# Self attention: row and first maximum ahead of a block's scores, and four loops written out

## The chip, the cores and the metric

The kernel runs on one core of a Trainium2 chip. The metric is device time in microseconds (us) of one execution, the median of the runs shown. A profiled execution gives the trace; every instruction time here comes from it. TensorE (PE, with PEld its weight loads), VectorE (DVE), ScalarE (ACT), GpSimd (POOL) and the DMA queue of SyncE (SP) run side by side and wait for each other through semaphores.

## What is computed

The input x is (2, 48, 48, 512): two images of 2304 tokens with 512 channels, in float32. Two layers, each `x = x + f(groupnorm(x))`:

```
layer 0:  qkv = x @ W_qkv + b_qkv            # heads of 32 channels, 8 + 8
          x_na   = softmax over a 7x7 window of (q k + rpb) times v   # first half
          x_self = softmax over all 2304 tokens of (q k) times v      # second half
          out = concat(x_na, x_self) @ W_proj + b_proj
layer 1:  q, k, v = x @ Wq, x @ Wk, x @ Wv   # 8 heads of 64 channels
          att = q k / 8 + time bias + particle bias, causal in time
          out = (softmax(att) @ v) @ Wo
```

## The kernel before

Five engine programs are written by hand, each with its own instruction stream and explicit semaphore waits. All five run the same list of phases (`run_phases`), with a barrier (`phase_end`, lines 434 to 439) after each: load, norm, then for each group of heads a projection and its attention, then the output projection; then the same for layer 1. The image loop (`B` = 2) is a loop on the engines (`Fori`). So are, inside it, the loops over groups: 2 for neighbourhood attention ("na"), 2 for self attention, 4 for causal attention. Inside `na` there is one more `Fori`, over the two pairs of heads of a group, on TensorE, VectorE and ScalarE.

**Self attention** (`selfa`, `self_item`). A group has 4 heads, taken in pairs. A unit is 384 queries of one pair; there are `UNITS` = 12 units per group. Scores are computed transposed, keys on the partitions: for each unit there are `NT` = 18 key tiles of 128, and for each tile two score matmuls (one per head) into one of two PSUM buffers `ST`. ScalarE takes the exponential of both in one instruction (L1116) into a ring of five buffers, and the products with the values (`pv`) collect the output of the unit in one bank. `scores(n)` waits for the exponential of tile n - 2. Scores and products go in blocks of `PB` = 3 tiles: three pairs of scores, then the products of the three tiles of the block before.

The softmax needs each query's maximum before its scores, so that of the *next* unit is computed beside the current one, by items that TensorE and VectorE go through in the same order: five "max" items (scores of 128 queries against all keys, in chunks; VectorE reduces each, L1364), a small reduction over the five (MM, L1369), and a "row" item, in which TensorE transposes the 128 maxima into a row (L881) and VectorE copies it into the operand of the coming scores (QS, L1351). "out" transposes a unit's output (L886), and VectorE divides it (L1356, L1359). The items take turns in three PSUM banks (`AM`): an item's matmul waits for VectorE to be done with the item three before it. The order is written out by hand in `BESIDE`: in block k of a unit, tile by tile,

```python
steps += [([("row", k - 1)] if k else []) + m[0:2], m[2:4], m[4:5] + ([("out", None)] if k == 1 else [])]
```

each list behind its tile's scores. The last row of a unit comes behind the products of its last block (`behind`). The first unit has no unit before it; its items (`AHEAD`) are spread over the matmuls that compute the values in the projection phase, two per token tile (`values`).

Of the kernel before, what the change touches and what calls it, by code (L numbers as in the profile page):

```python
# [44 lines left out]
NT = T // P  # L45
# [7 lines left out]
H0 = P // D0  # L53
G0 = 2
# [22 lines left out]
G1 = 4  # L77
# [39 lines left out]
def beside_blocks():  # L117


    steps = []  # L120
    for k in range(NT // PB):
        m = [("max", NC0 * k + i) for i in range(NC0)]
        steps += [([("row", k - 1)] if k else []) + m[0:2], m[2:4], m[4:5] + ([("out", None)] if k == 1 else [])]
    return steps


# [3 lines left out]
assert len(BESIDE) == NT  # L130


def beside(u, p):

    return [(kind, u - 1 if kind == "out" else u + 1, n) for kind, n in BESIDE[p]
            if (u > 0 if kind == "out" else u + 1 < UNITS)]


def behind(u, p):

    return [(LAST_ROW[0], u + 1, LAST_ROW[1])] if p == NT - 1 and u + 1 < UNITS else []

AHEAD = [(kind, 0, n) for p in BESIDE + [[LAST_ROW]] for kind, n in p if kind != "out"]
AHEAD_AT = [AHEAD[2 * t:2 * t + 2] for t in range(NT)]
RING_AT = {}
for _item in AHEAD + [i for u in range(UNITS) for p in range(NT) for i in beside(u, p) + behind(u, p)]\
        + [("out", UNITS - 1, None)]:
    RING_AT[_item] = len(RING_AT)  # L150
ITEMS = len(RING_AT)

# [93 lines left out]
def build(nc, a):  # L246
    ctx = ExitStack()
    with ctx:
# [193 lines left out]
        def run_phases(eng, setup, load, norm, proj, na, selfa, causal, outp, final):  # L442

            setup()
            phase_end(eng, 1)
            with eng.Fori(0, B) as b:
                ph = b * PH + 1
                load(b)
                phase_end(eng, ph + 1)
                norm(b, 0)  # L450
                phase_end(eng, ph + 2)
                with eng.Fori(0, G0) as g:
                    proj("na", b, g)
                    phase_end(eng, ph + g * 2 + 3)
                    na(b, g)
                    phase_end(eng, ph + g * 2 + 4)
                with eng.Fori(0, G0) as g:
                    proj("self", b, g)
                    phase_end(eng, ph + g * 2 + (3 + 2 * G0))
                    selfa(b, g)  # L460
                    phase_end(eng, ph + g * 2 + (4 + 2 * G0))
                outp(b, 0)
                phase_end(eng, ph + (3 + 4 * G0))
                norm(b, 1)
                phase_end(eng, ph + (4 + 4 * G0))
                with eng.Fori(0, G1) as g:
                    proj("causal", b, g)
                    phase_end(eng, ph + g * 2 + (5 + 4 * G0))
                    causal(b, g)
                    phase_end(eng, ph + g * 2 + (6 + 4 * G0))  # L470
                outp(b, 1)
                phase_end(eng, ph + (5 + 4 * G0 + 2 * G1))
                final(b)
                phase_end(eng, ph + (6 + 4 * G0 + 2 * G1))
# [263 lines left out]
        def _(pe):  # L738
# [70 lines left out]

            def na(b, g):  # L810
                n0 = b * (G0 * H0 * NT) + g * (H0 * NT)
                with pe.Fori(0, H0 // 2) as hp:
                    m0 = n0 + hp * (2 * NT)
                    total = 2 * NT

                    def scores(n, base=0):
                        slot, (t, cw, cls, lo, nb) = (n // NT) % 2, NA_TILES[n % NT]
                        if n % NT == 0:
                            pe.wait_ge(s_stk[slot], stk_base("na", b, g) + hp * STK_NA + STK_NA)

                        pe.wait_ge(n_ad, m0 + (CREDIT + n - RING + 1))
                        keys = KST[:, slot, :].rearrange("p (r c) -> p r c", c=HW)[
                            :, lo * BR:(lo + nb) * BR, COL0[cw]:COL0[cw] + BW]
                        bank = SC[:, (n % RING) * 512:(n % RING) * 512 + nb * BAND]
                        mm(bank, QS[:, slot, t * P:(t + 1) * P], keys, start=True, stop=True)\
                            .then_inc(n_sc, 1)

                    def pv(n):
                        t, cw, cls, lo, nb = NA_TILES[n % NT]
                        if n == 0:  # L830
                            pe.wait_ge(s_vb, (b * G0 + g + 1) * (CW * BR * 16))
                        pe.wait_ge(n_ev, m0 + (n + 1))
                        pe.wait_ge(n_nr, m0 + (CREDIT + n - 1))
                        for k in range(nb):
                            last = mm(OV_NA[n % 2], PT[0:BAND, n % 2, k * P:(k + 1) * P],
                                      Vb[0:BAND, cw * NB + lo + k, :],
                                      start=(k == 0), stop=(k == nb - 1))
                        last.then_inc(n_pv, 1)

                    for n in range(RING - 1):  # L840
                        scores(n)
                    for n in range(total):
                        if n + RING - 1 < total:
                            scores(n + RING - 1)
                        pe.wait_ge(n_ex, m0 + (n + 1))
                        nb = NA_TILES[n % NT][4]
                        for k in range(nb):
                            last = nc.tensor.transpose(TP[0:BAND, n % 2, k * P:(k + 1) * P],  # L848
                                                       Pb[:, (n % 4) * 512 + k * BAND:(n % 4) * 512 + (k + 1) * BAND],
                                                       ident[:, :])  # L850
                        last.then_inc(n_tp, 1)
                        if n >= 1:
                            pv(n - 1)
                    pv(total - 1)
# [35 lines left out]
            def selfa(b, g):  # L890
                gi = b * G0 + g
                u0 = gi * UNITS

                i0 = gi * ITEMS

                def scores(n):

                    u, t = n // NT, n % NT
                    pe.wait_ge(f_ex, u0 * NT + (CREDIT + n - 1))
                    for e in range(2):  # L900
                        if t == 0:

                            pe.wait_ge(f_cm, i0 + (CREDIT + RING_AT["row", u, (e + 1) * UT - 1] + 1))
                        last = mm(ST[:, n % 2, e, 0:CH], KEYS[u // NCH * 2 + e][:, t * P:(t + 1) * P],
                                  QUERIES[:, u % 3, e, :], start=True, stop=True)
                    last.then_inc(f_st, 1)

                def pv(n):

                    u, t = n // NT, n % NT  # L910
                    if t == 0:
                        pe.wait_ge(f_uc, u0 + (CREDIT + u))
                    pe.wait_ge(f_ex, u0 * NT + (CREDIT + n + 1))
                    for e in range(2):
                        last = mm(OU[VW * e:VW * e + VW, :], VX[:, t, (u // NCH * 2 + e) * VS:(u // NCH * 2 + e) * VS + VW],
                                  PP[n % PRING][:, e, :], start=(t == 0), stop=(t == NT - 1))
                    last.then_inc(f_pv, 1)

                for n0 in range(0, UNITS * NT, PB):
                    for n in range(n0, n0 + PB):  # L920
                        scores(n)
                        for it in beside(n // NT, n % NT):
                            self_item(gi, *it)
                    for n in range(n0 - PB, n0) if n0 else ():
                        pv(n)
                    for it in behind((n0 + PB - 1) // NT, (n0 + PB - 1) % NT):
                        self_item(gi, *it)
                for n in range(UNITS * NT - PB, UNITS * NT):
                    pv(n)
                self_item(gi, "out", UNITS - 1, None)  # L930
# [91 lines left out]
        def _(act):  # L1022
# [56 lines left out]

            def na(b, g):  # L1080
                n0 = b * (G0 * H0 * NT) + g * (H0 * NT)
                with act.Fori(0, H0 // 2) as hp:
                    m0 = n0 + hp * (2 * NT)

                    def copy(n):
# [92 lines left out]
        def _(dve):  # L1178
# [126 lines left out]

            def na(b, g):
                n0 = b * (G0 * H0 * NT) + g * (H0 * NT)
                with dve.Fori(0, H0 // 2) as hp:
                    m0 = n0 + hp * (2 * NT)
                    k0 = (b * (G0 * H0) + g * H0 + hp * 2) * NTAB  # L1310

# [59 lines left out]

            def selfa(b, g):
                for n in range(UNITS * NT):
                    for it in beside(n // NT, n % NT) + behind(n // NT, n % NT):
                        self_item(b, g, *it)
                self_item(b, g, "out", UNITS - 1, None)

# [186 lines left out]
```

## Time and profile before

| | |
|---|---|
| median of 3 runs | 4979.59 us (4971.06 to 4979.63) |
| profiled execution | 4978.75 us, its span 4977.0 us |
| TensorE matmuls / weight loads busy | 92% / 68% of the span |
| VectorE, ScalarE, GpSimd busy | 47%, 44%, 7% |
| mean granted clock of TensorE | 0.970 of 2.4 GHz |

Busy time of matmuls counts from the start of one to its modelled end, and several are under way at a time. The start of a weight load (PEld) therefore tells better when TensorE goes on. In a timeline row the bracket is the idle time of that engine before it and what ended it. "issue" is time for which the profile shows no releaser.

### The profile page before, as it was taken

How to read it: one execution, taken by the hardware profiler on the slowest of the kernel's cores; microseconds unless marked ns; L12 is line 12 of the kernel's file. 1: busy time of each engine (PE TensorE's matmuls, PEld its weight loads, DVE VectorE, ACT ScalarE, POOL GpSimd, SP SyncE). 2: the span in 40 equal slices, each digit the busy share in tenths (PEclk: the TensorE clock that was granted, in tenths of full speed). 3: DMA queues.
4: the chain of work that ended last, by engine and by line, in shares of the span. 5: the costliest groups of instructions: out<-in, count | busy, mean ns of one | idle time of the engine just before them, and what ended most of it. 6: DMA issues, size and time to landing. Idle time of an engine off the chain costs nothing.

```text
span 4977.0 us, 82848 instructions
## 1 busy us (share of the span) xinstructions
PE 4573.7 (92%) x27056; PEld 3405.2 (68%) x27056; DVE 2318.0 (47%) x5894; ACT 2212.5 (44%) x3966; POOL 339.4 (7%) x364
## 2 busy tenths in 40 slices
PE   3899999999989999999968899999998999999998
PEld 2778555555568787878748775545554887878786
DVE  3545665566344343434236456636663333334342
ACT  0545454355335353535316445543552453535352
POOL 0323000000000000000004220000000000000000
PEclk7999999999999999999989999999999999999999
DMA  3532000200130202020153510001002202020202
GB/s 133 113 89 59 14 11 6 47 12 8 36 95 1 46 1 46 1 46 1 34 167 74 113 43 11 10 12 40 13 6 85 45 1 45 1 46 1 46 1 77
DMA packets 87810, 203.62 MB, mean 41 GB/s; under 512 B 13640, under 2 KB 60616, under 8 KB 76112
## 3 DMA queue, kind: packets, MB, share of 16 engines
q1 hardware_dynamic: 87376, 198.20, 15.7%
q8 instruction: 228, 3.74, 0.3%
q14 instruction: 206, 1.69, 0.1%
HBM read 59.44 MB, written 34.91 MB: 19 GB/s over the span
## 4 chain that ended last, share of the span: by engine, by line
PE 85%; DVE 6%; issue 4%; ACT 2%; DMA 2%; DVEq 1%; SPq 1%; ACTq 0%; POOLq 0%
PE SC L740 39%; PE OV L740 31%; PE TP L960 7%; PE TP L740 3%; DVE cmax L1364 3%; PE TP L848 3%; DVE QS L1351 1%; PE TP L881 1%; PE TP L989 1%; DVEq L439 1%; ACT PT L1139 1%; DMA QS<-QL 0%; PE TP L763 0%; PE TP L886 0%; DMA res_d<-XN 0%
## 5 line engine op out<-in xcount | busy, mean ns | idle before, releaser
L740 PE MATMUL OV<-VC,PT 128*128 128x129 f32 (+2 forms) x5856 | 828.9, 279 | 4.6 <-DVE YT L1399 2.2
L740 PEld LDWEIGHTS OV<-VC,PT 128*128 128x128 f32 (+2 forms) x5856 | 741.6, 191 | 60.9 <-DVE YT L1399 23.1
L1385 DVE TENSOR_REDUCE cmax<-SC 128x1 f32<-128x512 f32 (+7 forms) x848 | 496.2, 593 | 609.1 <-PE SC L740 604.1
L1132 ACT ACTIVATE Pb<-SC,nmax 128x512 f32<-128x512 f32 (+7 forms) x848 | 505.9, 609 | 306.5 <-PE TP L960 247.6
L740 PE MATMUL SC<-KST,QS 128*128 128x512 f32 (+8 forms) x1384 | 584.7, 426 | 55.0 <-DMA QS<-QL 37.7
L1139 ACT ACTIVATE PT<-TP 128x512 f32<-128x512 f32 (+2 forms) x848 | 455.5, 539 | 397.1 <-PE OV L740 370.0
L1116 ACT ACTIVATE Pb<-SC 128x768 f32<-128x768 f32 x520 | 421.1, 811 | 406.1 <-PE OV L740 213.6
L740 PE MATMUL SC<-XN,Wg 128*128 128x384 f32 x1536 | 524.4, 505 | 63.4 <-issue 39.9
L1364 DVE TENSOR_REDUCE cmax<-TP 128x1 f32<-128x512 f32 (+1 forms) x952 | 563.2, 622 | 24.8 <-PE TP L740 18.9
L740 PEld LDWEIGHTS SC<-XN,Wg 128*128 128x128 f32 x1536 | 302.9, 198 | 277.7 <-issue 88.7
L960 PE MATMUL TP<-ident,Pb 128*128 128x128 f32 (+2 forms) x2928 | 456.3, 276 | 20.6 <-ACT PT L1139 18.6
L1116 ACT ACTIVATE PX<-SC 128x768 f32<-128x768 f32 x344 | 278.2, 811 | 271.1 <-PE OV L740 142.3
L740 PE MATMUL OV<-Pb,VX 128*64 128x384 f32 x2080 | 393.2, 494 | 0.0
L960 PEld LDWEIGHTS TP<-ident,Pb 128*128 128x128 f32 (+2 forms) x2928 | 334.1, 138 | 83.9 <-issue 34.4
L740 PEld LDWEIGHTS SC<-KST,QS 128*128 128x128 f32 (+1 forms) x1384 | 264.7, 192 | 117.5 <-issue 50.8
L1364 DVE TENSOR_REDUCE cmax<-SC 128x1 f32<-128x512 f32 x488 | 314.0, 643 | 37.6 <-PE SC L740 34.8
L740 PE MATMUL SC<-KH,QL 128*128 128x512 f32 (+7 forms) x848 | 300.9, 355 | 0.0
L740 PE MATMUL SC<-KG,qoh 128*128 128x512 f32 (+7 forms) x848 | 300.1, 354 | 0.0
L740 PE MATMUL OV<-PX,VX 128*64 128x384 f32 x1376 | 266.4, 494 | 0.0
L1450 POOL TENSOR_SCALAR Wg<-Wg 128x512 f32<-128x512 f32 x16 | 23.9, 1493 | 3480.9 <-DVEq L439 3480.9
L740 PE MATMUL SC<-yT,Wo 128*128 128x384 f32 x768 | 252.5, 488 | 0.0
L740 PE MATMUL SC<-QS,KST 128*128 128x384 f32 x864 | 241.5, 357 | 7.0 <-DVE QS L1351 4.0
(136 smaller groups left out, 5762.4 us busy)
## 6 DMA issues: line engine op xcount, KB each, us to landing
res<-res_d SPq DMA_DIRECT2D x96, 192.0 KB, 2.3
QS<-QH SPq DMA_DIRECT2D x32, 576.0 KB, 5.9
KST<-KH SPq DMA_DIRECT2D x48, 288.0 KB, 4.8
Wg<-in_wgrp SPq DMA_DIRECT2D x17, 768.0 KB, 7.2
KST<-KL SPq DMA_DIRECT2D x40, 288.0 KB, 4.6
YT<-in_x SPq DMA_DIRECT2D x6, 1536.0 KB, 10.7
res_d<-XN SPq DMA_DIRECT2D x6, 1536.0 KB, 5.7
QS<-QH SPq DMA_DIRECT2D x32, 288.0 KB, 5.4
```

The source lines that it names most:

```text
L439: eng.drain().then_inc(s_bar, 1)
L740: return nc.tensor.matmul(*args, skip_group_check=True, **kw)
L848: last = nc.tensor.transpose(TP[0:BAND, n % 2, k * P:(k + 1) * P], Pb[:, (n % 4) * 512 + k * BAND:(n % 4) * 512 + (k + 1) * BAND], ident[: ...
L881: last = nc.tensor.transpose(bank[0:D0, 0:P], MM[:, n % 2, :].bitcast(F32), ident[:, :])
L960: last = nc.tensor.transpose(TP[0:r, at % 2, k:k + P], Pb[:, p:p + r], ident[:, :])
L989: last = nc.tensor.transpose(TP[:, n % 2, k * P:(k + 1) * P], YT[:, n, k * P:(k + 1) * P], ident[:, :])
L1116: nc.scalar.activation(PP[n % PRING], ST[:, n % 2, :, 0:CH], ACT.Exp).then_inc(f_ex, 1)
L1132: nc.scalar.activation(Pb[:, p], SC[:, p], ACT.Exp, bias=nmax[:, n % RING:n % RING + 1])\
L1139: nc.scalar.activation(PT[:, at % 2, 0:w], TP[:, at % 2, 0:w], ACT.Copy).then_inc(c_ev, 1)
L1351: nc.vector.tensor_copy(QUERIES[3 * D0:4 * D0, u % 3, e, i * P:(i + 1) * P], bank[0:D0, 0:P]).then_inc(f_cm, 1)
L1364: nc.vector.tensor_reduce(cmax[:, m + c:m + c + 1], bank[:, 0:SELF_CHUNKS[c][1]], AX.X, ALU.max).then_inc(f_cm, 1)
L1385: nc.vector.tensor_reduce(cmax[:, m + c:m + c + 1], SC[:, o:o + L1_CHUNKS[n % NT][c][1]], AX.X, ALU.max).then_inc(c_cm, 1)
```

## The change

In a block of the self attention, the row of the block before and the first maximum now come in front of the first pair of scores (side 0); the other four maxima and the output transposes stay where they were (side 1). On TensorE alone the place of the items against scores and products changes; VectorE goes through the same items in the same order. The items of the first unit (`ahead`) get an order of their own: a block's row comes behind the first three maxima of the next block, not ahead of them. And the group loops of all three attentions on all engines, and the head-pair loop of `na` on TensorE, ScalarE and VectorE, become Python loops, so that every pass has instructions of its own. The image loop stays.

```diff
 def beside_blocks():
     steps = []
     for k in range(NT // PB):
         m = [("max", NC0 * k + i) for i in range(NC0)]
-        steps += [([("row", k - 1)] if k else []) + m[0:2], m[2:4], m[4:5] + ([("out", None)] if k == 1 else [])]
+        out = [("out", None)] if k == 1 else []
+        steps += [(([("row", k - 1)] if k else []) + m[0:1], m[1:2]), ([], m[2:4]), ([], m[4:5] + out)]
     return steps
...
-def beside(u, p):
+def beside(u, p, side):
-    return [(kind, u - 1 if kind == "out" else u + 1, n) for kind, n in BESIDE[p]
+    return [(kind, u - 1 if kind == "out" else u + 1, n) for kind, n in BESIDE[p][side]
             if (u > 0 if kind == "out" else u + 1 < UNITS)]
...
-AHEAD = [(kind, 0, n) for p in BESIDE + [[LAST_ROW]] for kind, n in p if kind != "out"]
+def ahead():
+    items = []
+    for k in range(2 * UT):
+        m = [("max", 0, NC0 * k + i) for i in range(NC0)]
+        items += m[0:3] + ([("row", 0, k - 1)] if k else []) + m[3:]
+    return items + [("row", 0, 2 * UT - 1)]
+AHEAD = ahead()
 AHEAD_AT = [AHEAD[2 * t:2 * t + 2] for t in range(NT)]
...
-                with eng.Fori(0, G0) as g:
+                for g in range(G0):
                     proj("na", b, g)
...
-                with eng.Fori(0, G0) as g:
+                for g in range(G0):
                     proj("self", b, g)
...
-                with eng.Fori(0, G1) as g:
+                for g in range(G1):
                     proj("causal", b, g)
...
-                with pe.Fori(0, H0 // 2) as hp:
+                for hp in range(H0 // 2):
...
                     for n in range(n0, n0 + PB):
+                        for it in beside(n // NT, n % NT, 0):
+                            self_item(gi, *it)
                         scores(n)
-                        for it in beside(n // NT, n % NT):
+                        for it in beside(n // NT, n % NT, 1):
                             self_item(gi, *it)
...
-                with act.Fori(0, H0 // 2) as hp:
+                for hp in range(H0 // 2):
...
-                with dve.Fori(0, H0 // 2) as hp:
+                for hp in range(H0 // 2):
...
                 for n in range(UNITS * NT):
-                    for it in beside(n // NT, n % NT) + behind(n // NT, n % NT):
+                    u, p = n // NT, n % NT
+                    for it in beside(u, p, 0) + beside(u, p, 1) + behind(u, p):
                         self_item(b, g, *it)
```

## Rows read from the trace of the kernel before

**Rows 1.** Window: length, busy us (instructions) of PE, PEld, DVE, ACT, POOL; clock, DMA.

```profile
545.00:866.00 321.00, 310.69 (x1560) 172.15 (x1560) 197.84 (x436) 162.98 (x206) 0.00 (x0) 1.00 0.03 8
```

**Rows 2.** Timeline of one self attention block: start, length, engine, what, idle time before.

```profile
558.38 0.20 PEld L740 LDWEIGHTS OV<-PX,VX 128*64 128x64 f32 x4
...
560.46 0.30 PEld L740 LDWEIGHTS SC<-QS,KST 128*128 128x128 f32 x2 [0.60 <-ACT PX L1116]
...
560.75 0.10 PEld L881 LDWEIGHTS SC<-ident,MM 128*32 128x32 f32 x1
...
561.20 1.74 ACT L1116 ACTIVATE Pb<-SC 128x768 f32<-128x768 f32 x2 [1.09 <-PE SC L740]
561.23 0.28 DVE L1351 CAST QS<-SC 32x128 fp32r<-32x128 f32 x1 [1.50 <-PE SC L881]
561.27 0.42 PEld L740 LDWEIGHTS SC<-QS,KST 128*128 128x128 f32 x2
...
562.29 0.19 PEld L740 LDWEIGHTS TP<-KST,QS 96*128 96x128 f32 x1 [0.42 <-DVE cmax L1364]
...
563.20 0.20 PEld L740 LDWEIGHTS OV<-Pb,VX 128*64 128x64 f32 x4
```

**Rows 3.** Timeline of a block of the last unit, with no items beside it.

```profile
849.44 0.19 PEld L740 LDWEIGHTS SC<-QS 128*128 128x128 f32 x1 [0.60 <-ACT PX L1116]
...
850.18 0.81 ACT L1116 ACTIVATE PX<-SC 128x768 f32<-128x768 f32 x1 [1.10 <-PE SC L740]
...
851.04 0.19 PEld L740 LDWEIGHTS SC<-QS 128*128 128x128 f32 x1 [0.95 <-ACT PX L1116]
...
851.59 0.20 PEld L740 LDWEIGHTS OV<-Pb,VX 128*64 128x64 f32 x4 [0.25 <-issue]
```

**Rows 4.** Timeline: a row behind a unit's products, and the block with output transposes.

```profile
570.10 0.09 PEld L881 LDWEIGHTS SC<-ident,MM 128*32 128x32 f32 x1 [0.60 <-issue]
...
570.43 0.28 DVE L1351 CAST QS<-SC 32x128 fp32r<-32x128 f32 x1 [1.06 <-PE SC L881]
...
573.14 0.20 PEld L740 LDWEIGHTS OV<-PX,VX 128*64 128x64 f32 x4
...
576.00 0.28 DVE L1351 CAST QS<-SC 32x128 fp32r<-32x128 f32 x1 [1.50 <-PE SC L881]
...
578.25 0.31 PEld L886 LDWEIGHTS SC<-ident,PT 128*128 128x128 f32 x3 [0.41 <-DVE cmax L1364]
...
578.72 0.20 PEld L740 LDWEIGHTS OV<-Pb,VX 128*64 128x64 f32 x4 [0.17 <-issue]
```

**Rows 5.** Window and waits (total, times, longest) of one stretch with first maxima.

```profile
483.90:512.40 28.50, 23.04 (x171) 20.66 (x170) 20.41 (x44) 2.77 (x5) 0.00 (x0) 1.00 0.36 77
...
PE TP L881 <- DVE MM L1369: 4.7, 6, 0.8
```

**Rows 6.** Waits over the whole span: total, times, longest.

```profile
PE SC L740 <- issue: 39.9, 8, 5.4
```

**Rows 7.** Chain in order of time: first and last of four head-pair pieces.

```profile
219.03 5.36 issue
...
2850.19 5.43 issue
```

**Rows 8.** Timeline: first matmuls of a self projection behind na.

```profile
451.50 2.84 PE L740 MATMUL SC<-XN,Wg 128*128 128x384 f32 x8 [1.38 <-DVEq L439]
```

**Rows 9.** Windows: four self projections (first, last, sum), then six causal (first, sum).

```profile
451.50:483.85 32.35, 32.35 (x106) 19.58 (x107) 7.27 (x12) 7.18 (x13) 10.28 (x7) 1.00 0.34 71
...
3333.35:3368.40 35.05, 35.05 (x106) 20.92 (x107) 7.28 (x12) 7.19 (x13) 6.93 (x4) 0.92 0.31 64
sum 133.84, PE 133.84 PEld 80.56 DVE 29.09 ACT 28.72 POOL 35.20; mean PE 33.46 PEld 20.14 DVE 7.27 ACT 7.18 POOL 8.80
...
1651.02:1688.30 37.28, 37.28 (x130) 23.32 (x131) 11.82 (x19) 5.89 (x12) 2.43 (x2) 0.93 0.32 68
...
sum 224.65, PE 224.64 PEld 140.16 DVE 71.99 ACT 36.64 POOL 14.77; mean PE 37.44 PEld 23.36 DVE 12.00 ACT 6.11 POOL 2.46
```

More of the change, by code:

```diff
@@ L141, in behind @@
     return [(LAST_ROW[0], u + 1, LAST_ROW[1])] if p == NT - 1 and u + 1 < UNITS else []
-AHEAD = [(kind, 0, n) for p in BESIDE + [[LAST_ROW]] for kind, n in p if kind != "out"]
+def ahead():
[5 more added lines that the diff above has]
+AHEAD = ahead()
 AHEAD_AT = [AHEAD[2 * t:2 * t + 2] for t in range(NT)]
 RING_AT = {}
-for _item in AHEAD + [i for u in range(UNITS) for p in range(NT) for i in beside(u, p) + behind(u, p)]\
-        + [("out", UNITS - 1, None)]:
+for _item in AHEAD + [i for u in range(UNITS) for p in range(NT)
+                      for i in beside(u, p, 0) + beside(u, p, 1) + behind(u, p)] + [("out", UNITS - 1, None)]:
     RING_AT[_item] = len(RING_AT)
```

## Prediction

> **What bounds the kernel now.** I read the page first: TensorE is by far the busiest engine, and most of the chain that ended last is its own work. So I looked for the places where TensorE waits in the stages that the diff touches, and for what ends each wait: the order of time of a block, the waits, the chain, and windows with the granted clock.
>
> The self attention stage runs in blocks of three key tiles: three pairs of score matmuls, the five maxima and the transposed maximum ("row") of the next unit between them, then the products of the three tiles before. One block lasts 563.20 - 558.38 = 4.82 us, product to product [rows 2]. Inside it the fourth maximum (562.29) waits 0.42 us for VectorE. Read backwards: VectorE starts its copy of the row at 561.23, after 1.50 us with nothing to do, since the row goes to TensorE (560.75) only behind the first score pair (560.46). So the chain is products, scores, row, copy, first reduction, fourth maximum: VectorE starts late, and TensorE waits for it later.
>
> In the stretch of the projection that computes the first unit's maxima, TensorE is busy for 23.04 of 28.50 us; of the rest, 4.7 us are six waits of a row for the small reduction in front of it [rows 5].
>
> At the ends of the written loops, eight projections start after 39.9 us of idle TensorE that nothing in the profile releases (two self, six causal), and the head-pair loop of the neighbourhood attention ("na") has four such pieces in the chain that ended last, 5.36 + 3.70 + 4.31 + 5.43 = 18.8 us [rows 6, 7].
>
> **Self attention, ordinary block.** Nothing is added or removed; row and first maximum move in front of the first scores, on TensorE alone. VectorE's order of items stays, and no DMA moves. SP's query loads wait on finished score tiles as before.
>
> VectorE gains: the row is loaded straight after the products, and where that already happens (between units) the copy starts 570.43 - 570.10 = 0.33 us behind it [rows 4]. Now it starts 561.23 - 560.46 = 0.77 us after the products. So the first reduction is 0.44 us earlier, more than the 0.42 us wait, which goes.
>
> What is late next: the third score pair needs the first pair's exponential, for there are two score buffers. Before, row, two maxima and a second pair lay between them; now row and first maximum don't. The last unit, which has no maxima beside it, shows this wait bare [rows 3]: load of the first pair 849.44, exponential 850.18 (0.81 long), load of the third pair 851.04, which is 0.05 after the exponential's end; products 851.59, another 0.55 later. The new block is this chain with row and one maximum ahead of it. From row load to an exponential I have one row: row at 560.75, two maxima, the second pair, and its exponential at 561.20 + 1.74 - 0.81 = 562.13, so 1.38 us [rows 2]. That holds one maximum more than the new order, and a row that waits behind running scores. Row and two maxima lie between the loads at 560.75 and 561.27, so a maximum is a little under half of 0.52: 0.24. The row's wait is what its copy comes later than between units: 561.23 - 560.75 = 0.48 against 0.33 [rows 2, 4], so 0.15. 1.38 - 0.24 - 0.15 is 0.99; I take 1.0. Bounds are 0.74 (both moved items free, as in the bare pair) and 1.38 (nothing saved).
>
> Sum: 1.0 + 0.81 + 0.05 puts the third load at 1.86; 0.55 to the products, plus 0.13 for the last, half-width maximum: 2.54; the products last 560.46 - 558.38 = 2.08. Block: 4.62, against 4.82: 0.20 gained. With the bounds 4.36 and 5.00.
>
> **Blocks with an output transposition.** One block in each of units 1 to 10 carries the output transposes of the unit before. It lasts 578.72 - 573.14 = 5.58; its transposes wait for the third reduction (578.25), 2.25 after the copy of the row starts (576.00) [rows 4]. With the copy at 0.33 they start at 2.58, the products 0.47 later, and the block is 2.58 + 0.47 + 2.08 = 5.13: 0.45 gained.
>
> Per group and image, 66 blocks have maxima beside them: 10 x 0.45 + 56 x 0.20 = 15.7. Four of these: **63 us**. Bounds: with ordinary blocks of 4.36, 4 x (4.5 + 56 x 0.46) = 121 gained; with 5.00, 4 x (4.5 - 56 x 0.18) = 22 lost. Blocks between units are counted as ordinary ones.
>
> **First maxima in the projection.** Three maxima now go between a block's small reduction and its row. Five of the six waits are covered by them, and the last stays: 5/6 of 4.7 is 3.9, and 5/6 of all the idle time, 28.50 - 23.04 = 5.46, is 4.5 [rows 5]. VectorE is busy for 20.41 us there, so the shortened stretch of about 24 us still holds it. Four times 4.2: **17 us** (bounds 0 and 18).
>
> **Loops written out.** A forward step from one stage to the next, na to self projection, shows 1.38 us of idle TensorE, a barrier [rows 8]. The eight looped steps have 4.99 us on average [rows 6]. What goes is 39.9 - 8 x 1.38 = **29 us**. For the head-pair loop the four pieces go, since the following head's scores are already in their banks by then: **19 us**. Per-instruction cost: the waits keep a register in either form, since the image loop remains, so I price that at nothing (a few us either way).
>
> The Trainium skill (Runtime: NRT & Kernel Launch, Instruction fetch mechanics) says that a taken branch whose target lies outside a small window of instructions stalls on a fetch, while straight code is streamed. By it both terms go entirely, as taken, and by its opposite (rival D) neither does; the trace agrees with it in that the forward step has no such gap [rows 8].
>
> **The clock behind the loop ends.** After a forward step the self projection takes 32.35 us at full granted clock (1.00, 2.4 GHz), in both images; after the looped steps the same work takes longer, 35.05 in the worse one at a mean clock of 0.92, so that a part of it ran at the lower level, 1.2 GHz. All four take 133.84, so 4.4 are lost [rows 9]. The six causal projections that follow a loop end take 224.65 / 6 = 37.44 us at 0.92 to 0.93; 37.44 x 0.927 is 34.7 at full clock, so 2.7 each, 16 together. If the idle time shrinks from 5 to 1.4 us, the clock should stay, as it does behind the forward step. I take the 16 and half of the 4.4 (its last transposes wait on a copy, which thins TensorE's work before the barrier): **18 us** (bounds 0 and 21).
>
> **Sum.** 63 + 17 + 29 + 19 + 18 = 146. The profiled execution took 4978.75 us (span 4977.0); the median shown is 0.84 above it. 4978.75 - 146 = **4833 us**, a span near 4831.
>
> **Rivals.**
> A. *The exponential's wait eats the whole move.* If the row-to-exponential time is 1.2 instead of 1.0, the ordinary block is 4.82 again and 224 x 0.20 = 45 are missing: 4878. For: 1.38 is the only complete row. Against: it holds a maximum that is no longer there.
> B. *Matmul busy time is right.* TensorE is busy 310.69 of 321 us in the stage [rows 1]: if that is work, four stages can give back 4 x 10.3 = 41 us, not 63, and the time is 4855. Against: inside the block the loads stand still for 0.42 us at one place alone [rows 2], and over the stage they are busy 172.15 of the 321 us. The Trainium skill (Trainium Kernel Development and Optimization, Performance Expectations) calls matmul busy time a bad measure because matmuls are pipelined; by that rule the limit of 41 falls and the 63 stand; the trace agrees as far as the loads show it.
> C. *The clock still falls at each step*: 4833 + 18 = 4851.
> D. *Straight code stalls as the loop did*, the fetch only being moved: loops and clock give nothing, 4833 + 66 = 4899. Against: first passes of the same code, before any branch, show no such gap; the forward step is one.
> E. *Slower.* The third score pair is late by so much that the blocks lose more than all else gives. Place: row-to-exponential time. The other terms give 83, so over 224 blocks the loss must exceed 93 for a measurable slowdown, 0.42 each: block over 5.24, that time over 1.62. At 1.7 (block 5.32, 0.50 lost in each, 112 in all, and nothing from the output blocks) it gives 4978.75 - 83 + 112 = 5008. The 1.38 row, with more in it, speaks against.
> F. *TensorE without the exponential's wait*: the block falls to 4.36 (the 0.74 bound). 4833 - (121 - 63) = 4775.
>
> **How the numbers follow.** Forecast (4808 to 4848): 0.52; C and B, near it: 0.18; A: 0.10; D: 0.07; F: 0.08; E: 0.02; smaller or mixed gains that come out within 0.2% (10 us, what a measurement of this kernel can tell): 0.03. The range has to take in A and D and may leave out F and E: 4800 to 4900. Faster 0.95, same 0.03, slower 0.02.
>
> **What would show it.** Block 4.62 and output block 5.13 in the stage; the fourth maximum no longer waiting for VectorE; the third score load waiting for ScalarE, 0.05 behind its end; VectorE's idle time ahead of the row's copy shorter by some 0.4. Row waits in the projection down from six to one. No unreleased idle at eight projections and at four head-pair steps; causal projections 34.7 long at 1.00. Wrong would be: a block of 4.8 or more with the wait at the third scores (A, E), or gaps of 4 us left in straight code (D).

## The result and the profile after

The changed kernel takes **4799.11 us** (median of 4 runs, 4795.00 to 4800.28) against 4975.33 us of the kernel before (4 runs beside it): ratio 0.9645, 95% interval 0.9628 to 0.9661, so it is faster by 176 us. The forecast was 4833, with a range from 4800; the time lies 0.9 us below that range. The profiled execution takes 4799.25 us, its span 4797.5, the mean granted clock is 0.978.

A line of the changed kernel is 10 to 13 lines further down: L740 is now L750, L881 is L891, L1116 is L1128, L1351 is L1363, L1364 is L1376, L439 is L449; in the kernels of the experiments they are shifted by a few lines.

First the block of the self attention, in the timeline of the changed kernel; it answers to [rows 2].

```profile
543.51 0.20 PEld L750 LDWEIGHTS OV<-Pb,VX 128*64 128x64 f32 x4 [0.19 <-ACT Pb L1128]
...
545.60 0.09 PEld L891 LDWEIGHTS SC<-ident,MM 128*32 128x32 f32 x1 [0.60 <-issue]
...
545.92 0.28 DVE L1363 CAST QS<-SC 32x128 fp32r<-32x128 f32 x1 [1.27 <-PE SC L891]
...
546.58 1.51 ACT L1128 ACTIVATE PX<-SC 128x768 f32<-128x768 f32 x2 [1.35 <-PE SC L750]
...
546.98 0.19 PEld L750 LDWEIGHTS TP<-KST,QS 96*128 96x128 f32 x1
...
547.45 0.30 PEld L750 LDWEIGHTS SC<-QS,KST 128*128 128x128 f32 x2 [0.28 <-ACT PX L1128]
...
548.12 0.20 PEld L750 LDWEIGHTS OV<-Pb,VX 128*64 128x64 f32 x4 [0.20 <-ACT PX L1128]
```

The block lasts 548.12 - 543.51 = 4.61 us (before 4.82). The row's copy starts 0.32 behind the row. The fourth maximum (546.98) has no bracket: its wait for VectorE is gone. The third scores (547.45) wait instead, for the exponential that starts at 546.58 and, at 0.81 each, ends at 547.39, 0.06 before.

Second the stages: windows from one barrier to the next, of which only the sum over all of a kind is shown (length, then busy us of PE, PEld, DVE, ACT, POOL). In the kernel before, in this order: four self attentions; four self projections; the six causal projections behind another causal group; four neighbourhood attentions; eight causal attentions.

```profile
sum 1430.86, PE 1377.99 PEld 763.93 DVE 882.64 ACT 721.22 POOL 0.00; mean PE 344.50 PEld 190.98 DVE 220.66 ACT 180.31 POOL 0.00
sum 259.03, PE 227.47 PEld 164.59 DVE 112.53 ACT 39.82 POOL 41.41; mean PE 56.87 PEld 41.15 DVE 28.13 ACT 9.95 POOL 10.35
sum 321.44, PE 291.54 PEld 205.94 DVE 83.17 ACT 50.24 POOL 33.92; mean PE 48.59 PEld 34.32 DVE 13.86 ACT 8.37 POOL 5.65
sum 508.75, PE 442.13 PEld 420.27 DVE 307.33 ACT 338.91 POOL 212.10; mean PE 110.53 PEld 105.07 DVE 76.83 ACT 84.73 POOL 53.02
sum 1645.44, PE 1604.93 PEld 1425.76 DVE 665.56 ACT 923.22 POOL 34.46; mean PE 200.62 PEld 178.22 DVE 83.19 ACT 115.40 POOL 4.31
```

The same five of the changed kernel:

```profile
sum 1363.59, PE 1337.14 PEld 755.95 DVE 886.40 ACT 692.90 POOL 0.00; mean PE 334.28 PEld 188.99 DVE 221.60 ACT 173.23 POOL 0.00
sum 226.43, PE 219.75 PEld 161.94 DVE 114.13 ACT 39.76 POOL 41.40; mean PE 54.94 PEld 40.49 DVE 28.53 ACT 9.94 POOL 10.35
sum 280.81, PE 275.68 PEld 198.24 DVE 83.16 ACT 42.48 POOL 48.89; mean PE 45.95 PEld 33.04 DVE 13.86 ACT 7.08 POOL 8.15
sum 480.06, PE 434.47 PEld 413.54 DVE 307.45 ACT 345.69 POOL 211.52; mean PE 108.62 PEld 103.38 DVE 76.86 ACT 86.42 POOL 52.88
sum 1634.99, PE 1597.99 PEld 1423.67 DVE 667.59 ACT 925.75 POOL 34.44; mean PE 199.75 PEld 177.96 DVE 83.45 ACT 115.72 POOL 4.30
```

The differences are 67.3, 32.6, 40.6, 28.7 and 10.5 us, together 179.6; the two profiled executions differ by 179.5, so all other stages together give nothing.

Third what was waited for. The group of the projections' matmuls in the kernel before and in the changed one, with the idle time of TensorE ahead of it:

```profile
L740 PE MATMUL SC<-XN,Wg 128*128 128x384 f32 x1536 | 524.4, 505 | 63.4 <-issue 39.9 <-DVEq L439 23.6
```

```profile
L750 PE MATMUL SC<-XN,Wg 128*128 128x384 f32 x1536 | 503.8, 490 | 30.4 <-DVEq L449 30.4
```

The 39.9 us of [rows 6] are gone, 33.0 of the 63.4 net. In the stretch with the first maxima, the waits of a row have shrunk from six, 4.7 us [rows 5], to one (waits: total, times, longest):

```profile
PE TP L891 <- DVE MM L1381: 0.8, 1, 0.8
```

And the clock: the first of six causal projections, and the worse self projection of [rows 9], over the lengths that they should have at full clock (length, busy, clock, DMA).

```profile
1583.41:1618.11 34.70, 34.70 (x131) 21.98 (x131) 12.47 (x19) 6.01 (x13) 7.97 (x4) 1.00 0.36 76
```

```profile
3202.69:3235.04 32.35, 32.35 (x108) 19.54 (x108) 7.52 (x14) 7.17 (x13) 10.17 (x7) 1.00 0.35 72
```

Both stand at 1.00 and hold 131 and 108 matmuls, where the longer windows of [rows 9] hold 130 and 106.

### The profile page after: what moved, and what is told of

Read it like the earlier page. It is cut to its first block, busy times and chain, and to the rows that moved or that the text cites. A ratio compares the mean times of both kernels' runs of the same rounds, so it can differ in the third digit from the quotient of the medians.

```text
span 4797.5 us, 81766 instructions
## 1 busy us (share of the span) xinstructions
PE 4493.2 (94%) x27056; PEld 3376.5 (70%) x27056; DVE 2324.7 (48%) x5894; ACT 2177.7 (45%) x3958; POOL 358.7 (7%) x364
## 4 chain that ended last, share of the span: by engine, by line
PE 91%; DVE 2%; ACT 2%; DMA 2%; issue 1%; SPq 1%; DVEq 1%; ACTq 0%; POOLq 0%
PE SC L750 43%; PE OV L750 32%; PE TP L972 7%; PE TP L750 4%; PE TP L858 3%; PE TP L891 1%; PE TP L1001 1%; DVEq L449 1%; ACT PT L1151 1%; DMA QS<-QL 0%; PE TP L773 0%; PE SC L891 0%; DMA res_d<-XN 0%; PE TP L896 0%; DMA YT<-in_x 0%
## 5 line engine op out<-in xcount | busy, mean ns | idle before, releaser
L750 PE MATMUL OV<-VC,PT 128*128 128x129 f32 (+2 forms) x5856 | 826.5, 279 | 1.2 <-DVE YT L1412 0.5
L750 PEld LDWEIGHTS OV<-VC,PT 128*128 128x128 f32 (+2 forms) x5856 | 740.5, 190 | 54.0 <-DVE YT L1412 15.2
L750 PE MATMUL SC<-KST,QS 128*128 128x512 f32 (+8 forms) x1384 | 579.5, 422 | 54.9 <-DMA QS<-QL 37.1
L1128 ACT ACTIVATE Pb<-SC 128x768 f32<-128x768 f32 x520 | 408.7, 809 | 381.1 <-PE SC L750 209.7
L1376 DVE TENSOR_REDUCE cmax<-TP 128x1 f32<-128x512 f32 (+1 forms) x952 | 564.4, 622 | 10.0 <-PE TP L750 2.7
L750 PE MATMUL SC<-XN,Wg 128*128 128x384 f32 x1536 | 503.8, 490 | 30.4 <-DVEq L449 30.4
L750 PEld LDWEIGHTS SC<-XN,Wg 128*128 128x128 f32 x1536 | 292.8, 191 | 234.2 <-issue 36.8
L750 PE MATMUL OV<-Pb,VX 128*64 128x384 f32 x2080 | 393.2, 494 | 0.0
L1128 ACT ACTIVATE PX<-SC 128x768 f32<-128x768 f32 x344 | 272.2, 809 | 257.0 <-PE SC L750 143.7
L750 PEld LDWEIGHTS SC<-KST,QS 128*128 128x128 f32 (+1 forms) x1384 | 263.8, 192 | 94.7 <-issue 29.5
L1376 DVE TENSOR_REDUCE cmax<-SC 128x1 f32<-128x512 f32 x488 | 314.3, 644 | 10.1 <-PE SC L750 3.4
L750 PE MATMUL SC<-KH,QL 128*128 128x512 f32 (+7 forms) x848 | 300.5, 354 | 0.0
L750 PE MATMUL SC<-KG,qoh 128*128 128x512 f32 (+7 forms) x848 | 300.0, 354 | 0.0
L1463 POOL TENSOR_SCALAR Wg<-Wg 128x512 f32<-128x512 f32 x16 | 43.8, 2740 | 3369.1 <-DVEq L449 3369.1
L750 PE MATMUL OV<-PX,VX 128*64 128x384 f32 x1376 | 266.4, 494 | 0.0
L750 PE MATMUL SC<-yT,Wo 128*128 128x384 f32 x768 | 252.5, 488 | 0.0
L750 PEld LDWEIGHTS OV<-Pb,VX 128*64 128x64 f32 x2080 | 134.1, 136 | 158.2 <-issue 133.3
```

The lines of the kernel that those rows point to most:

```text
L750: return nc.tensor.matmul(*args, skip_group_check=True, **kw)
L1128: nc.scalar.activation(PP[n % PRING], ST[:, n % 2, :, 0:CH], ACT.Exp).then_inc(f_ex, 1)
L1376: nc.vector.tensor_reduce(cmax[:, m + c:m + c + 1], bank[:, 0:SELF_CHUNKS[c][1]], AX.X, ALU.max).then_inc(f_cm, 1)
L1463: nc.gpsimd.tensor_scalar(q, q, scale, None, ALU.mult).then_inc(s_ws, 1)
```

## The experiments

The theory after the result: the block is bound by the exponential as forecast, the loop ends are each engine's own standstill behind a branch, and what the forecast lacks lies in two stages that it priced too low or at nothing, neighbourhood and causal attention. The rivals were that the two halves of the change need each other, that another engine's standstill takes TensorE's place, and that VectorE's address arithmetic, not the clock, slowed the second pair of heads. Ratios are against the kernel before, run beside each.

### Order alone (e1_order)

All loops back, the order of the change kept (for all three group loops, and for `hp`):

```diff
-                for g in range(G0):
+                with eng.Fori(0, G0) as g:
```

> The new order of the items alone (blocks and first maxima); all loops stay loops. Theory, the parts add: the four self attention stages give the 67 us and the four self projections the 21 us by which these stages differ between the two kernels, so about 88 us less than before, near 4888 us, with blocks of 4.60, 4.84 and 5.14 us. Rival, the parts don't add: with the loops kept, the self projections show the same idle TensorE and low clock at their start, and the order gives less than 80 us or more than 95 us.

Measured: 4895.15 us, ratio 0.9839 (0.9822 to 0.9855). Self attentions, then self projections:

```profile
sum 1365.78, PE 1340.30 PEld 758.14 DVE 886.58 ACT 693.22 POOL 0.00; mean PE 335.08 PEld 189.54 DVE 221.64 ACT 173.31 POOL 0.00
```

```profile
sum 239.98, PE 223.40 PEld 163.37 DVE 114.25 ACT 39.75 POOL 41.38; mean PE 55.85 PEld 40.84 DVE 28.56 ACT 9.94 POOL 10.35
```

That is 65.1 and 19.0 us less than before, 84 together, and 81.5 by the medians. The rival, under 80 or over 95, falls.

### Loops alone (e2_loops)

The kernel before, with all `Fori` but the image loop turned into `range`, and `BESIDE` as it was.

> The four loops written out alone; the order of the items as before. Theory, the parts add: 12 us in the self projections, 41 us in the causal projections, 29 us in the neighbourhood attention and 10 us in the causal attention, as these stages differ between the two kernels: about 92 us less than before, near 4884 us, and self attention blocks of 4.82, 5.12 and 5.58 us. Rival: neighbourhood and causal attention gain by something else than the loops; then it is 66 us (what the prediction put down for loops and clock), near 4909 us.

Measured: 4885.45 us, ratio 0.9819 (0.9802 to 0.9835). The six causal projections are those of the changed kernel, and the self projections give 259.03 - 247.66 = 11.4:

```profile
sum 280.83, PE 275.71 PEld 198.27 DVE 83.16 ACT 42.46 POOL 48.88; mean PE 45.95 PEld 33.04 DVE 13.86 ACT 7.08 POOL 8.15
```

```profile
sum 247.66, PE 224.96 PEld 162.73 DVE 112.56 ACT 39.76 POOL 41.39; mean PE 56.24 PEld 40.68 DVE 28.14 ACT 9.94 POOL 10.35
```

So the loops are worth about 91 us, 25 more than the 66 that the forecast gave them, and neither half needs the other: by the medians the order gave 81.5 and the loops 91.2, together 172.8 of the 176.2, so the parts add to within 4 us.

### Only the head-pair loop written out (e3_hp)

```diff
-                with pe.Fori(0, H0 // 2) as hp:
+                for hp in range(H0 // 2):
```

(The same for `act` and `dve`; the group loops stay.)

> Only the head-pair loop of the neighbourhood attention written out (TensorE, ScalarE, VectorE); the group loops stay, so the outputs' column still comes from a register on VectorE. Both theories take the idle stretch at four steps away, 20.6 us between the last tile of one pair and the first of the next. Theory clock: the 36 tiles of the second pair were slower before (48.4 to 49.8 us, after 47.0) because the clock fell behind the idle stretch; they are faster here too, 28.7 us in all, near 4947 us. Theory register: they were slower because VectorE computed the output's address in front of each output; they stay at 48 us or more, and the gain is 20 to 22 us, near 4954 us.

Measured: 4960.73 us, ratio 0.9966 (0.9954 to 0.9979). The neighbourhood attention stages are almost those of the changed kernel, 482.85 us against 480.06. First the standstill between the two pairs of heads in the kernel before:

```profile
225.03 0.43 DVE L1331 CUSTOM_DVE_ANT_0 Pb<-SC,tab 128x264 f32<-128x264 f32 x1 [5.91 <-issue]
...
226.36 0.87 PE L848 MATMUL TP<-ident,Pb 128*88 128x128 f32 x3 [7.00 <-ACT Pb L1095]
```

It is VectorE that stands still there, 4.25 to 5.98 us in the four passes, with nothing that releases it. TensorE has gone on to the next head's first scores without a pause and then waits 5.4 to 7.1 us for what VectorE starts; in this kernel and in the changed one it waits 1.2 to 1.3. Then the first 10 us of the second pair of heads, in the kernel before, the changed one and this one (length, busy times, granted clock, DMA); of the four in each the first, and of this kernel the first two:

```profile
225.03:235.03 10.00, 8.67 (x50) 8.28 (x51) 5.42 (x25) 6.25 (x17) 3.91 (x6) 0.62 0.06 14
```

```profile
223.99:233.99 10.00, 8.74 (x74) 8.36 (x75) 7.33 (x35) 8.23 (x23) 5.52 (x8) 1.00 0.62 146
```

```profile
216.40:226.40 10.00, 8.92 (x76) 8.55 (x76) 7.25 (x34) 8.51 (x23) 5.75 (x8) 1.00 0.60 143
387.42:397.42 10.00, 8.93 (x62) 8.52 (x63) 5.94 (x28) 7.10 (x20) 4.97 (x7) 0.83 0.60 143
```

Before, the four stand at 0.62 to 0.77 and TensorE gets through 50 to 62 matmuls; with the loop written out, three of four stand at 1.00 with 76. The fourth stands at 0.83 with 62, though TensorE was idle for the same 1.32 us ahead of it; why stays open, and with it the stage gave 25.9 us, not the 28.7 of the clock theory. The register of the output's address is still there: VectorE is idle for 42.0 us ahead of these outputs, against 48.1 before and 10.1 in the changed kernel. So the clock theory holds for this stage, and the register theory (20 to 22 us) does not: behind the idle stretch TensorE ran at a mixture of its two levels, 1.2 and 2.4 GHz.

The time as a whole missed both forecasts, by a wait that neither had. This kernel's waits have ten unreleased starts of a projection, where before there are eight [rows 6]:

```profile
PE SC L740 <- issue: 52.0, 10, 6.5
```

The two new ones are the second neighbourhood projections: their stages take 50.0 and 48.4 us instead of 45.0 and 43.4. Writing out the inner loop put a second pass into the body of the outer loop, and that loop's end, free on TensorE before, now costs 5 us each time.

### TensorE's group loops alone (e4_pe)

```diff
-                with eng.Fori(0, G1) as g:
...
+                for loop in groups(eng, G1, eng is nc.tensor):
+                    with loop as g:
...
+        def groups(eng, n, out):
...
+            if out:
+                return [contextlib.nullcontext(g) for g in range(n)]
+            return [eng.Fori(0, n)]
```

> The three group loops written out in TensorE's program alone; all other engines, the head-pair loop and the order as before. Theory, TensorE's own branch is what the eight projections wait for: they start as in the changed kernel and give 40 us (causal) and 10 to 12 us (self), near 4924 us; the causal attention stages stay as they were, since the address register is VectorE's. Rival, ScalarE and VectorE, which stand still for 2.5 and 2.8 us behind the same branch, become the limit: each projection gives 1 to 2 us and the clock stays low, 10 to 20 us in all, near 4960 us.

Measured: 4925.09 us, ratio 0.9895 (0.9879 to 0.9912). No projection starts after an unreleased wait of TensorE any more. The causal projections, then two of the waits that remain:

```profile
sum 281.51, PE 275.70 PEld 198.26 DVE 82.06 ACT 50.16 POOL 33.91; mean PE 45.95 PEld 33.04 DVE 13.68 ACT 8.36 POOL 5.65
```

```profile
ACT L1065 <- issue: 26.3, 6, 4.5
...
DVE KG L513 <- issue: 21.1, 6, 3.8
```

ScalarE and VectorE still stand still at six loop ends, 4.4 and 3.5 us each, but the projections take 281.51 us against 280.81: 0.7 in all. TensorE's own branch was the price, and the rival falls.

### VectorE's causal loop kept (e5_dve)

The changed kernel, `groups(eng, G1, eng is not nc.vector)` for the causal groups.

> The changed kernel, but VectorE alone keeps the loop over the causal groups. Theory register: the causal attention stages gained their 10 us because VectorE no longer computes the output's address from the group's register in front of each output; they lose it again here, 1643 to 1645 us for the eight instead of 1635, and the projections stay at 46.8 us, since TensorE's branch is gone: about 4809 us. Rival: the 10 us came with the other engines' loops; the stages stay near 1635 us and the time near 4799 us. Second rival: VectorE's own 2.8 us behind its branch also delay the projections; then those are 48 us or more and the time is 4815 us or more.

Measured: 4806.48 us, ratio 0.9668 (0.9652 to 0.9684). First the output instruction of the causal attention in the kernel before, the changed one and this one (busy, mean ns, idle time of VectorE ahead of it), then the eight stages of this one:

```profile
L1399 DVE TENSOR_SCALAR YT<-OV,rden 128x64 f32 x288 | 81.7, 284 | 42.1 <-DVE rden L1397 2.5
```

```profile
L1412 DVE TENSOR_SCALAR YT<-OV,rden 128x64 f32<-128x64 f32 x288 | 81.7, 284 | 10.1
```

```profile
L1421 DVE TENSOR_SCALAR YT<-OV,rden 128x64 f32 x288 | 81.8, 284 | 42.1 <-DVE rden L1419 2.5
```

```profile
sum 1640.46, PE 1600.15 PEld 1421.83 DVE 665.73 ACT 925.70 POOL 34.43; mean PE 200.02 PEld 177.73 DVE 83.22 ACT 115.71 POOL 4.30
```

With the group in a register, VectorE stands still 32 us longer, 0.11 in front of each of 288 outputs. TensorE, which waits for the output's bank, is 5.5 us later over eight stages. That is half of the 10.5. Of the rest, some 3 us are three stages of the kernel before that stand at a clock of 0.99 and are about 1 us longer each; this kernel has none. Some 2 us stay unexplained. The second rival falls: the projections take 46.91 us each, against 46.80.

### Which chain binds the block: two maxima ahead, or the row alone (e7_two, e8_row)

```diff
-        steps += [(([("row", k - 1)] if k else []) + m[0:1], m[1:2]), ([], m[2:4]), ([], m[4:5] + out)]
+        steps += [(([("row", k - 1)] if k else []) + m[0:2], []), ([], m[2:4]), ([], m[4:5] + out)]
```

```diff
+        steps += [(([("row", k - 1)] if k else []), m[0:2]), ([], m[2:4]), ([], m[4:5] + out)]
```

> The changed kernel, but with the first two maxima ahead of the first scores instead of one. Theory, the ordinary block is the chain row, maximum, first scores, exponential, third scores: the second maximum delays the exponential by some 0.2 us, blocks of 4.80, and 224 of them cost 45 us: near 4845 us. Rival, the exponential's chain has slack behind another limit: blocks of 4.60 and 4799 us.

> The changed kernel, but with the row alone ahead of the first scores, the first maximum behind them. Theory, two chains bind the block nearly alike: the exponential is some 0.2 us earlier, but VectorE's first reduction starts some 0.45 us later, so the fourth maximum waits for it again and the third scores stand behind it: blocks of about 4.75, 34 us slower, near 4833 us. Rival, only the exponential binds: blocks of 4.40 and about 45 us faster, near 4754 us.

Measured: two maxima ahead 4834.86 us, ratio 0.9725 (0.9709 to 0.9741); the row alone 4836.90, ratio 0.9726 (0.9710 to 0.9742). Timeline of a block with two maxima ahead:

```profile
547.69 0.09 PEld L891 LDWEIGHTS SC<-ident,MM 128*32 128x32 f32 x1 [0.60 <-issue]
...
548.91 1.51 ACT L1128 ACTIVATE Pb<-SC 128x768 f32<-128x768 f32 x2 [1.58 <-PE SC L750]
...
549.77 0.30 PEld L750 LDWEIGHTS SC<-QS,KST 128*128 128x128 f32 x2 [0.51 <-ACT Pb L1128]
```

From row to exponential it is 1.22 instead of 0.98, the third scores follow 0.05 behind the exponential's end (549.72), and the block grows by nearly the same, 0.22, to 4.83. So the exponential binds the changed kernel's block. The output block stayed at 5.16, and the block between units at 4.84, which is why it cost 36 us and not 45. With the row alone ahead:

```profile
564.20 0.09 PEld L891 LDWEIGHTS TP<-ident,MM 128*32 128x32 f32 x1 [0.60 <-issue]
...
564.95 1.62 ACT L1128 ACTIVATE Pb<-SC 128x768 f32<-128x768 f32 x2 [1.12 <-PE SC L750]
565.11 0.69 DVE L1376 TENSOR_REDUCE cmax<-TP 128x1 f32<-128x512 f32 x1 [0.30 <-PE TP L750]
...
565.85 0.19 PEld L750 LDWEIGHTS TP<-KST,QS 96*128 96x128 f32 x1 [0.34 <-DVE cmax L1376]
565.96 0.19 PEld L750 LDWEIGHTS SC<-QS,KST 128*128 128x128 f32 x1
```

The exponential starts 0.75 behind the row, but the fourth maximum waits for VectorE again (0.34), and the third scores stand behind it, 0.20 after the exponential's end: block 4.65, output block 5.41, and the block between units 5.12, as long as in the kernel before. Both chains bind, and the order of the change is near the point where they are equal. My 4.75 for the ordinary block was too high. That the total, 38 us, came near the 34 expected was luck: by these lengths some 23 us lie in the output blocks (0.27 each) and the blocks between units (0.28 each), which the expectation did not price.

### Products in the place of the wait (e6_fill)

```diff
                     for n in range(n0, n0 + PB):
...
+                        if n0 and n == n0 + PB - 1:
+                            pv(n0 - PB)
                         scores(n)
...
-                    for n in range(n0 - PB, n0) if n0 else ():
+                    for n in range(n0 - PB + 1, n0) if n0 else ():
```

> The changed kernel, but in each block the products of the first tile of the block before come ahead of the third scores. Theory, the third scores' wait for the exponential (0.28 us in an ordinary block, 0.95 in a block of the last unit) is open time that products can fill: ordinary blocks 4.32 instead of 4.60, output blocks about 4.5 instead of 5.14, blocks of the last unit about 3.6 instead of 4.23; 26 us in each of four stages, near 4695 us. Rival, TensorE's matmuls are the limit of the block (93% busy), and the products only move: blocks of 4.55 to 4.60 and a time within 10 us of 4799.

Measured: 4815.49 us, ratio 0.9685 (0.9669 to 0.9701): slower than the changed kernel by 16. Both theories fall. The block lasts 563.29 - 558.54 = 4.75:

```profile
558.54 0.09 PEld L891 LDWEIGHTS TP<-ident,MM 128*32 128x32 f32 x1 [0.60 <-issue]
...
559.52 1.51 ACT L1130 ACTIVATE Pb<-SC 128x768 f32<-128x768 f32 x2 [1.55 <-PE SC L750]
...
560.39 0.20 PEld L750 LDWEIGHTS OV<-Pb,VX 128*64 128x64 f32 x4 [0.29 <-ACT Pb L1130]
561.19 0.30 PEld L750 LDWEIGHTS SC<-QS,KST 128*128 128x128 f32 x2 [0.60 <-ACT Pb L1130]
...
561.85 0.20 PEld L750 LDWEIGHTS OV<-PX,VX 128*64 128x64 f32 x4 [0.19 <-issue]
...
563.29 0.09 PEld L891 LDWEIGHTS TP<-ident,MM 128*32 128x32 f32 x1 [0.60 <-issue]
```

The bracket at 561.19 names ScalarE, but the exponential that these scores need ended at 560.33, 0.86 earlier. The same 0.60 stands in front of every row that follows products, where no exponential is awaited. So it is the passage from products to full-width matmuls that holds the loads, 0.60 out and 0.2 to 0.3 in, and this order pays it twice. Nor did the products fill the wait: the exponentials that they need had long ended, but they start 0.29 behind the load before them and 1.85 behind the row (560.39 - 558.54), just where the third scores of the changed kernel start (547.45 - 545.60). The Trainium skill (TensorEngine Tiling (Array Packing), Key Properties) says that changing the tiling mode drains TensorE; the products are on 128*64 tiles, the scores on 128*128, and the gaps around the products fit that rule. But the row's load, on 128*32, and the next one, on 96*128, both start at 558.54 with no gap between them, so the tile sizes alone do not say where a gap comes, and no run here isolates a drain.

### The short chunk first (e9_short5, e10_short, e11_short_row)

`SELF_CHUNKS` with its half-width chunk first; e10 is that alone, e9 also moves the fifth maximum ahead of the third scores, e11 also has the row alone ahead:

```diff
-SELF_CHUNKS = chunks_of(T)
+SELF_CHUNKS = chunks_of(T)[-1:] + chunks_of(T)[:-1]
```

> The changed kernel, but the half-width key chunk (256 keys) is the first of the five maxima instead of the last, and the fifth maximum goes in front of the third scores. Theory of two chains: the exponential comes 0.11 us earlier, and VectorE is done with the second item (the bank that the fifth maximum waits for) 0.27 us earlier, so the fifth maximum fits into the wait for the exponential, and 0.55 us after the third scores come the products, as in the last unit: ordinary blocks near 4.50, output blocks near 4.9, about 30 us less than the changed kernel, near 4770 us. Rival, the fifth maximum is late there too and pushes the third scores back: blocks of 4.60 or more and 4799 us or more.

> The changed kernel with the half-width key chunk first, nothing else moved. Theory of two chains: the exponential comes 0.11 us earlier, but the maximum behind the third scores is now one of full width, 0.1 us longer: ordinary blocks unchanged at 4.60; output blocks shorter by up to 0.25, since VectorE reaches the third reduction earlier: 0 to 10 us less than the changed kernel. Rival, one chain alone binds: blocks of 4.50 and about 25 us less.

> Half-width key chunk first, and the row alone ahead of the first scores (both maxima of the first tile behind them). Theory of two chains: VectorE's first reduction is late as with the row alone (0.45 us), but 0.27 us shorter, so its chain no longer holds up the fourth maximum; the third scores stand 0.05 us behind the exponential, which is 0.2 us earlier than in the changed kernel: ordinary blocks of 4.5 to 4.55, near 4785 us. Rival, VectorE's chain still binds through the fifth maximum: blocks of 4.65 as with the row alone, near 4830 us.

Measured: e9 4807.74 us (ratio 0.9662, 0.9646 to 0.9678); e10 4798.75 (0.9646, 0.9630 to 0.9662); e11 **4780.83** (0.9609, 0.9593 to 0.9625). In e9 the fifth maximum waits 0.40 us for VectorE and pushes the third scores back (ordinary blocks of 4.64), so its rival was right; e10 is a trade, as expected. A block of e11:

```profile
544.91 0.20 PEld L750 LDWEIGHTS OV<-Pb,VX 128*64 128x64 f32 x4 [0.31 <-ACT Pb L1128]
...
547.78 1.02 DVE L1376 TENSOR_REDUCE cmax<-TP 128x1 f32<-128x256 f32 x2 [0.18 <-PE TP L750]
...
548.26 0.19 PEld L750 LDWEIGHTS TP<-KST,QS 96*128 96x128 f32 x1
...
548.60 0.30 PEld L750 LDWEIGHTS SC<-QS,KST 128*128 128x128 f32 x2 [0.16 <-ACT PX L1128]
...
549.38 0.20 PEld L750 LDWEIGHTS OV<-Pb,VX 128*64 128x64 f32 x4 [0.30 <-ACT PX L1128]
```

VectorE's first reduction is late as in e8, but short, so the fourth maximum (548.26) no longer waits, and the early exponential counts: 4.47. This version beats both kernels, by 18 us the changed one.

## Where the prediction was right, and which steps failed

**Ordinary block: right.** 1.0 us from row to exponential was forecast, 545.60 to 546.58 is 0.98; 4.62 for the block, measured 4.61; the next wait, the third scores behind the exponential, came as named, at 0.06 instead of 0.05. Rival A (1.2) and E (over 1.62) fall with that row; e7 shows that each tenth there would have counted. F's block of 4.36 would need both moved items to be free; e7 prices one maximum at 0.22.

**Output block: right**, 5.13 forecast, 5.14 measured (products at 552.95 and 558.09). Its transposes wait for the third reduction, as named:

```profile
557.61 0.31 PEld L896 LDWEIGHTS SC<-ident,PT 128*128 128x128 f32 x3 [0.25 <-DVE cmax L1376]
```

What the forecast counted as ordinary, the block between units, fell from 5.12 to 4.84, so 0.28 and not 0.20: about 4 of the missing us. VectorE's idle time ahead of the copy fell by 0.23, not the 0.4 forecast: its work per block is constant, so its idle time falls by what the block does.

**Rival B, matmul busy time as a limit, fell.** 41 us were said to be the most that four stages can give back; they gave 67.3, and the busy time itself fell by 1377.99 - 1337.14 = 40.9. The Trainium skill's rule that this time is a bad measure (Trainium Kernel Development and Optimization, Performance Expectations) agrees.

**First maxima: 17 forecast, 19.0 (e1) to 32.6 - 11.4 = 21.2 (less e2) measured**, by the mechanism named, waits of a row from six to one.

**Loop ends: 29 forecast, 33.0 measured.** TensorE's own branch is the cause (e4). The term was small because a forward step was priced at the 1.38 us of one row; the eight written-out steps cost (30.4 - (63.4 - 39.9)) / 8 = 0.86 each. **Clock in these projections: 18 forecast;** 11.4 (e2) + 40.6 - 33.0 = 19.0 measured, with 1.00 in the six causal ones and in the stretch of [rows 9] of all four self projections. C and D fall.

**The steps that failed are two.** "For the head-pair loop the four pieces go ... 19 us": the stage gave 28.7. The pieces went, and with them 20.8 us: from the next head's first scores to the matmul behind them TensorE took 29.2 us in the four passes before, and takes 8.4 now. But the forecast carried the clock behind idle time only for the projections. In the four passes behind these pieces it was at 0.62 to 0.77 for 10 us, and e3 shows it come back; the remaining 8 us are put down to it. And "Per-instruction cost ... nothing (a few us either way)": the register stays in the waits, but it also stood in the address of every output, 0.11 us of VectorE each, about half of the 10.5 us by e5.

Missing from the sum are so 4 (self attention) + 4 (first maxima) + 5 (loop ends and clock) + 10 (neighbourhood attention) + 10 (causal attention) = 33: 4833 - 33 = 4800, where the time is. No mechanism had the wrong sign, and no miss made up for another: every term was too small, and the low end of the range was set without a bound for the last two.

## What to carry to other kernels

Before a loop is written out, look at every engine's idle time at its end, and price only the engine that the next stage waits for first; then look at the granted clock of the work behind each such standstill, and at what the loop's variable addresses, not only at what it waits for. When an order is changed by hand, find the two chains that meet at the next wait. Here the block was best where both arrived nearly together (e7, e8), and a further gain took a shorter item at the head of the chain (e11). And an open wait of TensorE was not free for work of another tile shape (e6).

## What the runs showed of the hardware

- What a loop end costs depends on the body: in e3 the neighbourhood group loop, free on TensorE before, cost it 5 us a time once the inner loop in its body was written out. The Trainium skill's rule on branch targets outside a small window (Runtime: NRT & Kernel Launch, Instruction fetch mechanics) fits, though no run here counts the instructions of a body.
- Each engine pays for itself: at the head-pair loop of the kernel before VectorE stood still for 4.25 to 5.98 us and TensorE went on; in e4, with TensorE's group loops alone written out, the projections were within 0.7 us of the changed kernel's.
- An output address from a register cost VectorE 0.11 us per instruction (e5: 42.1 us idle against 10.1 ahead of 288).
- From products on 128*64 tiles to full-width matmuls, TensorE's loads stood still for 0.60 us, the other way 0.2 to 0.3 (e6). What holds them stays open.
